# Scaling folded into rounding and subtract for fourteen of twenty-four weight pieces

### Which function is being tuned?

```python
# x, ctx: (8, 128, 256); a gated long convolution, then a mixture of 8 experts, top 1
x = x + tanh(g_xattn[0]) * xattn(ctx, ctx, layernorm(x), ssm_kernel, D, 8)   # causal convolution of products of ctx
h = layernorm(x)                                        # 1024 tokens of 256
route = sigmoid(h @ router_w)                           # (1024, 8)
e, p = argmax(route), max(route)
ffn = (silu(h @ gate_w[e]) * (h @ up_w[e])) @ down_w[e] # gate, up: 256 x 512, down: 512 x 256, fp32
x = x + tanh(g_ffn[0]) * ffn * p
```

### Which lines change?

ScalarE's separate scaling pass is kept for pieces 0 to 9, which GpSimd subtracts. For pieces 10 to 23 the rounding pass reads the unscaled piece and multiplies by 256 itself, after a wait for the piece's DMA group, and VectorE's subtract becomes one operation that multiplies the unscaled piece by 256 and subtracts the high part. The order of the other work is the same.

```diff
+        GROUP = PIECES // 4
+        assert GROUP < POOL_LOWS < 2 * GROUP
 ...
             def high(q):
-                act.wait_ge(wts_scaled, q + 1)
+                if q < POOL_LOWS:
+                    act.wait_ge(wts_scaled, q + 1)
+                else:
+                    act.wait_ge(wts_in[q // GROUP], 16 * GROUP)
                 if q < AHEAD:
                     act.wait_ge(conv_done[TR - 1], q + 2)
 ...
-                nc.scalar.activation(part(q, 0), whole(q), ACT.Copy).then_inc(high_made, 1)
+                nc.scalar.activation(part(q, 0), whole(q), ACT.Copy,
+                                     scale=1.0 if q < POOL_LOWS else WSCALE).then_inc(high_made, 1)
 
             def scale_weights(g):
-                act.wait_ge(wts_in[g], 16 * PIECES // 4)
-                with act.Fori(g * PIECES // 4, (g + 1) * PIECES // 4) as q:
+                act.wait_ge(wts_in[g], 16 * GROUP)
+                with act.Fori(g * GROUP, min((g + 1) * GROUP, POOL_LOWS)) as q:
                     nc.scalar.activation(whole(q), whole(q), ACT.Copy, scale=WSCALE).then_inc(wts_scaled, 1)
 
-            for g in range(3):
+            for g in range(2):
                 scale_weights(g)
                 high(g)
-            for q in range(3, HIGH_FIRST):
+            for q in range(2, HIGH_FIRST):
                 high(q)
 ...
             for q in range(HIGH_FIRST + 1, EARLY + 2):
                 high(q)
-            scale_weights(3)
 ...
             def split_low(q):
                 dve.wait_ge(high_made, q + 1)
-                nc.vector.tensor_tensor(part(q, 1), whole(q), part(q, 0), ALU.subtract).then_inc(dve_low, 1)
+                nc.vector.scalar_tensor_tensor(out=part(q, 1), in0=whole(q), scalar=WSCALE, in1=part(q, 0),
+                                               op0=ALU.mult, op1=ALU.subtract).then_inc(dve_low, 1)
```

### Where does the old version spend its time?

The page is one execution under the profiler, slowest core; times in us unless marked ns, Lnnn a source line. Parts: engine busy times, 40 slices in busy tenths (PEclk is TensorE's granted clock), DMA queues, the critical chain, the costliest instruction groups (busy, mean ns, idle before and its releaser), DMA issues.

```text
span 153.8 us, 2326 instructions
## 1 busy us (share of the span) xinstructions
PE 128.1 (83%) x582; PEld 76.1 (49%) x583; DVE 113.9 (74%) x216; ACT 82.8 (54%) x108; POOL 82.4 (54%) x83
## 2 busy tenths in 40 slices
PE   0187996399999999999958977899999999998830
PEld 0175352255444444458914424476766677665520
DVE  0039988959999999979687865999999854545230
ACT  3085439998959310654779915766787423332200
POOL 6005996239998899599751184015664452222040
PEclk9999999789999999999555799999999999999997
DMA  2899999999993000000005223102112121100000
GB/s 22 273 350 329 401 409 409 409 409 408 411 409 144 0 0 0 0 0 0 6 0 187 89 59 81 35 0 59 55 32 68 35 69 41 38 34 26 12 34 4
DMA packets 10315, 20.55 MB, mean 134 GB/s; under 512 B 1469, under 2 KB 6624, under 8 KB 10304
## 3 DMA queue, kind: packets, MB, share of 16 engines
q1 hardware_dynamic: 8816, 17.88, 31.4%
q0 software_dynamic: 1056, 2.51, 5.7%
q10 hardware_dynamic: 432, 0.01, 0.1%
HBM read 18.26 MB, written 2.53 MB: 135 GB/s over the span
## 4 chain that ended last, share of the span: by engine, by line
DVE 32%; issue 22%; PE 20%; POOL 9%; ACT 6%; DMA 5%; DVEq 2%; SPq 1%; POOLq 0%
PE banks L891 7%; DVE ring L576 6%; DVE att L585 6%; POOL out_dram L366 6%; DVE ring L573 5%; DMA xcs<-in_ctx_dram 3%; PE banks L768 3%; POOL xcs L357 3%; DVE att L552 3%; ACT qT L403 3%; DMA xcs<-rows_dram,fetch 2%; DVE stats L538 2%; PE banks L826 1%; DVE store_w L694 1%; ACT kT L403 1%
## 5 line engine op out<-in xcount | busy, mean ns | idle before, releaser
L891 PE MATMUL banks<-store_w,ring 128*128 x264 | 46.7, 326 | 2.9 <-DVE ring L698 1.1
L343 POOL TENSOR_TENSOR ring<-kT 128x440 f32 x32 | 34.1, 1095 | 18.0 <-DVE kT L528 9.9
L891 PEld LDWEIGHTS banks<-store_w,ring 128*128 128x128 f16 x264 | 24.9, 98 | 19.1 <-issue 4.8
L435 ACT ACTIVATE store_w<-store_w 128x1024 f16<-128x1024 f32 x24 | 24.4, 1049 | 13.7 <-PE banks L802 13.7
L366 POOL DMA_INDIRECT out_dram<-ring,store x11 | 11.1, 1005 | 33.3 <-DVE ring L720 33.3
L351 POOL TENSOR_TENSOR store_w<-store_w 128x1024 f16<-128x1024 f32 x10 | 21.1, 2136 | 4.5 <-ACT store_w L435 4.5
L440 ACT ACTIVATE store_w<-store_w x24 | 23.1, 1040 | 0.0
L585 DVE TENSOR_REDUCE att<-ring 128x1024 f32 (+1 forms) x16 | 19.5, 1227 | 0.0
L357 POOL DMA_INDIRECT xcs<-rows_dram,fetch x11 | 13.5, 1230 | 11.1 <-DVE miss L675 6.6
L800 PE MATMUL banks<-ring,store_w 128*128 128x416 f32 x32 | 15.4, 565 | 4.0 <-DVE ring L576 4.0
L694 DVE TENSOR_TENSOR store_w<-store_w 128x1024 f16<-128x1024 f32 x14 | 17.0, 1219 | 0.0
(11 more groups left out here) (115 smaller groups left out, 158.2 us busy)
## 6 DMA issues: line engine op xcount, KB each, us to landing
store_w<-in_L_ffn_gate_w_dram SPq DMA_DIRECT2D x8, 512.0 KB, 13.7
store_w<-in_L_ffn_up_w_dram SPq DMA_DIRECT2D x8, 512.0 KB, 14.4
store_w<-in_L_ffn_down_w_dram SPq DMA_DIRECT2D x8, 512.0 KB, 14.8
store_w<-kpad_dram SPq DMA_DIRECT2D x4, 512.0 KB, 5.8
rows_dram<-ring SPq DMA_DIRECT2D x1, 1036.0 KB, 5.5
xcs<-in_ctx_dram SPq DMA_DIRECT2D x2, 512.0 KB, 5.8
xcs<-in_x_dram SPq DMA_DIRECT2D x2, 512.0 KB, 5.8
xcs<-rows_dram,fetch POOLq DMA_INDIRECT x11, 3.3
```

The costliest lines, as they stand in the source:

```text
L343: nc.gpsimd.tensor_tensor(kv[:, u, a].rearrange("p (r n) -> p r n", r=APART), strided(k, 0, [(B, APART), (1, SB)]), strided(k, LEFT * B, [ ...
L435: nc.scalar.activation(part(q, 0), whole(q), ACT.Copy).then_inc(high_made, 1)
L891: mm = nc.tensor.matmul(out, x_parts[:, x_low, k * P:k * P + P], w.rearrange("p o n -> p (o n)"), start=first, stop=(k == chunks - 1 and x ...
```

### What were the times without the change?

| what | value |
|---|---|
| time, median of 3 runs | 154.45 us (154.43 to 158.06) |
| profiled execution, its own time | 155.49 us |
| span in the trace | 153.8 us |
| TensorE busy (matmul) | 128.1 us, 83% |
| VectorE busy | 113.9 us, 74% |
| ScalarE busy | 82.8 us, 54% |
| GpSimd busy | 82.4 us, 54% |
| rounding passes of ScalarE, x24 | 24.4 us, 1049 ns each |
| scaling passes of ScalarE, x24 | 23.1 us, 1040 ns each |
| subtracts of GpSimd, x10 | 21.1 us, 2136 ns each |
| subtracts of VectorE, x14 | 17.0 us, 1219 ns each |

### What was predicted before the run?

Where the change acts, the prediction took ScalarE not to bound the kernel but to wait for TensorE; only VectorE's subtracts could move the end. So 154.45 + 0.1 = 154.55 us, range 153.8 to 155.5 us.

### Did it help?

Change in run time: +1.9%.

The changed kernel took 157.47 us (median of 4 runs, 157.22 to 157.59). Beside the lower executions of the kernel before, the ratio is 1.0194, 95% interval 1.0169 to 1.0219, so that first comparison says slower by 1.9%. The kernel before, however, gave 154.43, 154.45, 158.06 and 158.47 us in the same comparison: its own spread is wider than the difference.

| program | executions | lowest to highest us | median us |
|---|---|---|---|
| before, all comparisons | 38 | 152.84 to 158.75 | 156.72 |
| changed, all comparisons | 10 | 154.32 to 157.59 | 156.83 |

What follows compares the result with a forecast made beforehand.

Steps and rivals of the forecast that it cites:

- All 14 removed scaling passes lie ahead of waits for TensorE, so they buy nothing.: ScalarE, convolutions (eight) and last group (six): removing 14.6 us of passes only lengthens waits for TensorE and gains nothing.
- A scale in the rounding pass is free.: ScalarE's rounding passes: multiplying inside them should cost nothing, as scaling passes are no longer than rounding passes without a scale.
- The three-operand subtract takes 1.25 us instead of 1.22 us and adds 0.3 us at most.: VectorE's subtract of 1024 elements: some 0.03 us more each; ten in the first expert steps give 0.3 us at most.
- The bound of 0.3 us: First expert steps: most that all ten VectorE subtracts on the chain could add, part of it hidden by TensorE's work.
- The rival by which the new form runs at half the rate: VectorE's subtract, both tensors in SBUF: ten each add about 1.2 us less slack, about 164 us; over 2% slower 0.07.
- The sum starts from 154.45 us, the rest of the kernel as it was.: Whole kernel: the forecast took 154.45 us as the starting time and added 0.1 us for the change.

### Why was the prediction wrong on the time and right on the change?

The prediction said 154.55 us, within 2%. The first comparison gave 157.47 us, and 154.45 us was the median of three executions of the kernel before.

**The main cause of the measured 3 us is not the change: the same program moves by as much from execution to execution.** The unaltered changed kernel took 154.32 to 157.59 us in 10 executions and the unaltered kernel before 152.84 to 158.75 us in 38, with medians of 156.83 and 156.72 us. Then small matrix products of no use were put into TensorE's idle stretches in both kernels; in the one trace of each, the granted clock so stayed at 1.00 from 14 to 36 us. Nine executions of each lay within 151.89 to 153.34 us, with means of 152.73 us before and 152.75 us changed; the others, four and five, lay within 155.62 to 156.94 us, again in both. The change is worth 0.0 us, to about 0.4 us either way. In the two traces of the first comparison, 2.06 us apart at the last store, 1.99 us had come in by ScalarE's first rounding pass, while both kernels still issued the same work: 0.79 us before the first scaling pass, and the rest with a third convolution that ran longer at the lower clock (granted clock 0.79 before and 0.57 changed, from 28 to 36 us). Nor is there a sign that the change makes long executions more likely: under 155 us are 10 of 38 executions before and 2 of 10 changed, and with the products 9 of 13 and 9 of 14.

Point by point:

- *All 14 removed scaling passes lie ahead of waits for TensorE, so they buy nothing.* Right. The last wait for the convolutions stayed at 8.23 us, but two before it grew from 2.08 to 3.73 us and from 2.58 to 8.23 us, and the wait ahead of the expert stage grew from 3.40 to 9.66 us. The kernel before with only its subtract put into the three-operand form keeps 24 scaling passes; its trace and one of the changed kernel, with 10, had the same course of the clock, and both took 122.7 us from the first scaling pass to the end. What the change took off ScalarE is 13.4 us of busy time, a little less than the 14.6 us that the prediction counted, as passes issued back to back overlap (six in 5.77 us).
- *A scale in the rounding pass is free.* Right: 1048 ns against 1049 ns.
- *The three-operand subtract takes 1.25 us instead of 1.22 us and adds 0.3 us at most.* The estimate was slightly high: it takes 1219 ns, exactly the tensor form's mean, and with that form alone the kernel took 153.79 to 156.68 us, within the times of the kernel before. The bound of 0.3 us was wide besides: it took ten subtracts to be on the chain of waits, and in the trace of the kernel before two of them are. The rival by which the new form runs at half the rate, for 164 us, did not happen.
- *The sum starts from 154.45 us, the rest of the kernel as it was.* This step failed: the rest of the kernel does not keep its time from one execution to the next. Of the three executions that gave 154.45 us one took 158.06 us; 154.45 us lies near the low end of the kernel's 38 executions, whose median is 156.72 us, and the changed kernel's is 156.83 us. The range of 153.8 to 155.5 us was drawn for the effect of the change alone, and not for the kernel's own spread, which was plain in those three executions.

What tells long executions from short ones, as far as the traces show: in two traces of the same changed program, 155.8 and 152.6 us long, TensorE's granted clock is at its lower level, 1.2 GHz, at different places. In the long one (which has another fall within 14 to 22 us) it falls in an idle stretch of TensorE from 26.2 to 30.2 us, is 0.57 from 28 to 36 us, and the third convolution and the start of the fourth run in it; in the short one it falls at the end of an idle stretch from 18.8 to 21.9 us and is back at 1.00 before the third convolution. The Trainium skill, "TensorE: Matmul & The Clock Gate", section "HAM oscillation — how this bites in real kernels", tells of a kernel whose waits for DMA let the clock drop time and again; the traces agree in that these two falls each come with an idle stretch (the long trace's other fall, at 15 us, came within products that had begun at 13.57 us). The fall shifts the engines against each other, too: VectorE's last two copies of q (the normalised x, transposed) took 2.15 us where GpSimd's products had started 0.13 us ahead of them, and 0.46 us where they had ended 0.36 us before GpSimd started. The Trainium skill, "SBUF — State Buffer", section "Who interferes with whom", has the sentence "Issue order, not op shape, decides who blocks"; the long trace agrees in that the copies, which came second, took longer, while in the short one the two did not overlap. The last convolution released ScalarE 3.59 us earlier in the short trace (60.87 against 64.46 us); of this 1.25 us are there when the third convolution begins, and 3.41 us when VectorE gets its result. That the clock and this collision make them, and that the collision follows from the order of the clock's falls, is read from the traces; that filling the idle stretches takes the early falls away was tried, and in the one trace of each kernel it did.

What stays open: why an execution comes out long or short, and why all four executions of the changed kernel in the first comparison came out long, 157.22 to 157.59 us, when six later ones took 154.32 to 157.00 us. The two traces with the idle stretches filled have a late fall, between 140 and 146 us, after an unexplained idle stretch of TensorE of 1.93 and 1.59 us; there the last store but one came 3.26 and 2.92 us later after the store before it than in the short trace. Both are long executions, and whether the short ones of these kernels lack this place no trace shows. The mean clock of an execution does not tell its length: with the products, one of the kernel before took 152.39 us at 0.948 and another 156.17 us at 0.955.

### What carries over to other kernels?

Before a change of a per cent is priced, look at the executions of the kernel before: if three of them spread over 2%, the level itself is uncertain by that, and a first comparison can call no change at all 1.9% slower. Compare traces from a mark that both kernels reach by the same work, and check the granted clock by stretches first: a difference that is there before the changed instructions run is not theirs. Work taken off an engine that then waits for another is worth nothing; here 13.4 us of ScalarE's busy time went into waits, unseen in the time.

### What did the runs show of the hardware?

The issue of GpSimd's first gather depends on which comes first, the gather or two VectorE subtracts with both inputs in SBUF. In the trace of the kernel before it began 0.03 us ahead of them and took 1.15 us; in the first trace of the changed kernel it began 0.21 us behind them and took 2.03 us, and the first block was normalised 3.88 us instead of 2.94 us after the issue began. Over all eight traces, three began 0.03 us ahead, and the issue took 1.15 us in each. Five began 0.18 to 0.63 us behind and took 1.60 to 2.06 us, and in each the issue ended 0.11 or 0.12 us before the second subtract did, as if it had waited for the subtracts. Both orders occur with and without the 14 scaling passes, and both forms of the subtract do it: with the tensor form in place, a gather that began 0.25 us behind the subtracts took 1.98 us. From the routing's exponential to the first normalised block it took 13.58 us in the first trace of the changed kernel, and 13.58 us as well in the kernel before with filled idle stretches, against 12.99 us in the kernel before as it was: the 0.59 us of the first pair come about without the change.

And 1024 elements take the same time with the extra multiplication as without it: the 24 rounding passes a mean of 1048 ns, with a factor in 14 of them, against 1049 ns with none, and the subtract 1219 ns in either form.
